# The prefix's decays are broadcast from ScalarE's DMA queue instead of SyncE's

## The edit

`load_carried`, with the same two transfers into `cp`, moves from SyncE's queue to ScalarE's. On SyncE it stood between the two halves of the own decays, right after the first; on ScalarE it is issued after `silu_conv(3)` and before the first tap of unit 4. The wait for the written decays moves with it.

```diff
--- before.py
+++ after.py
@@ -312,14 +312,6 @@
                 sp.dma_start(m[:, n * GROUPS // 2:(n + 1) * GROUPS // 2, :, :].rearrange("p d h t -> p (d h t)"),
                              decay_rows[0, heads, :].rearrange("h t -> (h t)").partition_broadcast(P)).then_inc(decays_in[n], 16)
 
-            def load_carried():
-                if unmet(sp, decays_out, 2 * 16):
-                    sp.wait_ge(decays_out, 2 * 16)
-                for a in range(2):
-                    heads = slice(a * HEADS // 2, (a + 1) * HEADS // 2)
-                    sp.dma_start(cp[HD * a:HD * a + HD, :, :].rearrange("p j t -> p (j t)"),
-                                 decay_rows[1, heads, :].rearrange("h t -> (h t)").partition_broadcast(HD)).then_inc(carried_in, 16)
-
             def load_wo(half):
                 tiles = slice(half * CT // 2, (half + 1) * CT // 2)
                 sp.dma_start(wo_sb[:, tiles, :], wo[half]).then_inc(loaded_wo[half], 16)
@@ -351,7 +343,6 @@
             load_gu(3)
             load_wz(1)
             load_decays(0)
-            load_carried()
             load_gu(2)
             load_decays(1)
             load_wo(0)
@@ -846,6 +837,14 @@
                 act.dma_start(decay_rows[1].rearrange("(a j) t -> j a t", a=2), decay_t[:, 1, :]).then_inc(decays_out, 16)
                 is_free(act.activation(carry[:], pb[:, 0:HEADS], ACT.Exp), "cum")
 
+            def load_carried():
+                if unmet(act, decays_out, 2 * 16):
+                    act.wait_ge(decays_out, 2 * 16)
+                for a in range(2):
+                    heads = slice(a * HEADS // 2, (a + 1) * HEADS // 2)
+                    act.dma_start(cp[HD * a:HD * a + HD, :, :].rearrange("p j t -> p (j t)"),
+                                  decay_rows[1, heads, :].rearrange("h t -> (h t)").partition_broadcast(HD)).then_inc(carried_in, 16)
+
             def place_bc():
                 pb = await_full(act, "sb")
                 made(act.activation(s_own[:], pb[:, 0:P], ACT.Copy), "sb_ready")
@@ -927,6 +926,7 @@
             gate_silu(0)
             silu_z(0)
             silu_conv(3)
+            load_carried()
             first_tap(4)
             place_eye()
             silu_conv("bc")
```

## The program it belongs to

```python
def step(h, inp):
    x_t, dt_t, B_t, C_t = inp
    dA = jnp.exp(A[None, :] * dt_t)
    dBx = dt_t[..., None, None] * x_t[..., None] * B_t[:, None, None, :]
    h = dA[..., None, None] * h + dBx
    y = jnp.einsum('bhps,bs->bhp', h, C_t) + D_param[None, :, None] * x_t
    return (h, y)
...
x = L0_attn_x
xn = _layernorm(x, axis=-1)
s = _L0_attn_ref(xn, ...)          # mamba2, then x + h, then the MLP
g = _silu(_L0_ffn_ref(xn, ...))    # 8 experts, top 2, and a shared one
x = x + s * g
```

## The kernel as it stood

| | |
|---|---|
| time, median of 3 runs | 84.64 us (84.61 to 84.65) |
| time of the profiled execution | 85.52 us |
| span of the slowest core (4), of all cores | 83.7 us, 81.3 to 83.7 us |
| busy: PE, DVE, ACT, POOL | 93%, 70%, 66%, 59% |
| packets' time in SyncE's queue (q1), in ScalarE's (q10), of 16 engines' span | 72.4%, 1.3% |
| `decay_rows` written by ScalarE's queue | issued 15.9 us, landed 22.96 us |
| `m`, first half: issued, to landing | 23.0 us, 10.8 us |
| `cp`: issued, to landing | 23.4 us, 11.4 and 14.5 us, the two issues 1.75 us together |
| `m`, second half: issued, to landing | 25.8 us, 17.2 us |
| ScalarE, first tap of unit 4 starts | 27.13 us |

### Its profile

The page is one execution under the profiler, slowest core; times in us unless marked ns, Lnnn a source line. Parts: engine busy times, 40 slices in busy tenths (PEclk is TensorE's granted clock), DMA queues, the critical chain, the costliest instruction groups (busy, mean ns, idle before and its releaser), DMA issues.

```text
span 83.7 us, 1473 instructions; the slowest of 8 cores (81.3 to 83.7 us)
## 1 busy us (share of the span) xinstructions
PE 77.8 (93%) x496; PEld 63.5 (76%) x496; DVE 58.2 (70%) x137; ACT 55.5 (66%) x127; POOL 49.6 (59%) x50
## 2 busy tenths in 40 slices
PE   6988998999999999959989999999999999999950
PEld 2346878869986999946857999688788988878940
DVE  0474726989894993893999989978355299644560
ACT  2323359599999988694955993399969099527300
POOL 1088229700529529296986999988991200899800
PEclk9999999999999999999999999999999999999998
DMA  1979999999999999999999999999994000000002
GB/s 13 225 202 237 319 330 299 332 326 344 350 331 325 309 160 196 194 184 394 418 340 291 340 346 328 351 325 348 317 329 196 12 0 0 0 0 8 0 0 63
DMA packets 4407, 19.01 MB, mean 227 GB/s; under 512 B 496, under 2 KB 1456, under 8 KB 3248
## 3 DMA queue, kind: packets, MB, share of 16 engines
q1 hardware_dynamic: 3872, 18.57, 72.4%
q10 hardware_dynamic: 528, 0.35, 1.3%
HBM read 18.75 MB, written 0.16 MB: 226 GB/s over the span
## 4 chain that ended last, share of the span: by engine, by line
PE 46%; DMA 35%; ACT 5%; SPq 4%; DVE 4%; issue 2%; ACTq 0%; DVEq 0%
DMA cp<-decay_rows 17%; DMA wx_sb<-in_wx 10%; PE bank L1226 8%; DMA decay_rows<-decay_t 8%; PE bank L1245 7%; PE bank L1169 6%; PE bank L1263 4%; PE bank L1207 4%; PE bank L1283 2%; PE bank L1181 2%; PE bank L1266 2%; ACT acc L734 2%; PE bank L1157 2%; PE bank L1197 2%; ACT wx_hi L822 2%
## 5 line engine op out<-in xcount | busy, mean ns | idle before, releaser
L384 DVE SCALAR_TENSOR_TENSOR acc<-bank,pack_b,acc 128x255 f32<-128x255 f32 (+2 forms) x36 | 14.8, 473 | 2.7 <-ACT acc L734 2.1
L1169 PE MATMUL bank<-wgu_sb,xr 128*128 128x352 f32 x40 | 12.9, 466 | 1.3 <-DVE acc L384 1.3
L1003 POOL TENSOR_TENSOR acc<-acc,last_tap 128x506 f32<-128x506 f32 x6 | 7.6, 1264 | 9.9 <-DVE acc L384 9.8
L1008 POOL TENSOR_TENSOR m<-m,s_own 128x512 f32<-128x512 f32 x8 | 10.1, 1275 | 2.4 <-DVE m L401 2.4
L1169 PEld LDWEIGHTS bank<-wgu_sb,xr 128*128 128x128 f32 x40 | 7.3, 190 | 5.0 <-DVE acc L384 1.7
L401 DVE TENSOR_TENSOR_SCAN m<-m,bank 128x512 f32<-128x512 f32 x8 | 9.6, 1210 | 1.7 <-DMA m<-decay_rows 1.7
L992 POOL TENSOR_TENSOR wx_lo<-wx_sb,wx_hi 128x256 fp32r<-128x256 f32 (+1 forms) x8 | 8.0, 1014 | 3.4 <-ACT wx_hi L822 3.3
L734 ACT ACTIVATE acc<-bank,pack_b 128x256 f32<-128x256 f32 x16 | 8.9, 570 | 1.2 <-POOL acc L1003 1.2
L1226 PE MATMUL bank<-wo_sb,cp 128*128 128x256 f32 x32 | 7.8, 382 | 0.0
L1157 PE MATMUL bank<-xrT,wz_sb 128*128 128x128 f32 x64 | 7.6, 275 | 0.0
L1157 PEld LDWEIGHTS bank<-xrT,wz_sb 128*128 128x128 f32 x64 | 7.5, 192 | 0.2
(11 more groups left out here) (152 smaller groups left out, 180.3 us busy)
## 6 DMA issues: line engine op xcount, KB each, us to landing
wgu_sb<-in_wgu SPq DMA_DIRECT2D x5, 704.0 KB, 15.7
wz_sb<-in_wz SPq DMA_DIRECT2D x2, 1024.0 KB, 16.2
m<-decay_rows SPq DMA_DIRECT2D x2, 1024.0 KB, 14.0
wo_sb<-in_wo SPq DMA_DIRECT2D x2, 1024.0 KB, 22.3
mi_sb<-in_mi SPq DMA_DIRECT2D x2, 1024.0 KB, 26.0
wd_sb<-in_wd SPq DMA_DIRECT2D x1, 1792.0 KB, 29.3
wx_sb<-in_wx SPq DMA_DIRECT2D x3, 512.0 KB, 9.6
cp<-decay_rows SPq DMA_DIRECT2D x2, 512.0 KB, 13.0
```

The costliest lines, as they stand in the source:

```text
L384: ins = dve.scalar_tensor_tensor(a, pb[:, jj * SEQ:jj * SEQ + SEQ - s], conv_w[:, tile, TAPS - 1 - s:TAPS - s], a, ALU.mult, ALU.add)
L1003: made(pool.tensor_tensor(place, place, last_tap_place(unit)[:, :, TAPS - 1:SEQ], ALU.add), "last_tap_ready")
L1008: made(pool.tensor_tensor(m[:, d, :, :], m[:, d, :, :], s_own[:].unsqueeze(1).to_broadcast([P, 4, P]), ALU.mult), "m_ready")
L1169: ins = pe.matmul(pb[:, 0:BLK], xnT[:, k, :], w[:, gu, k, :], start=(k == 0), stop=(k == KH - 1))
```

## Forecast, written ahead of the run

The prediction took m's first half as the last thing awaited where the change acts, with TensorE setting the end from 37.74 us. Its sum was 84.6 + 2.7 = 87.3 us, range 84.9 to 89.0 us.

## Measured

Slower: a run takes 5.6% more time than it did.

The kernel after the change took 90.23 us (median of 4 executions, 89.16 to 94.67) against 84.65 us: ratio 1.056, 95% interval 1.049 to 1.064. The change costs 5.6 us. In the execution of 94.67 us one die ran at a lower clock, and the ratio leaves it out. The profiled execution took 89.16 us (85.52 us before), so the two traces show 3.6 us of it.

What follows compares the result with a forecast made beforehand.

Steps and rivals of the forecast that it cites:

- the direction: Whole kernel: the change makes it slower, chance 0.77, against 0.13 faster and 0.10 within 0.2%.
- the one forecast: First half of m lands late beside cp, and the delay passes whole to the taps and TensorE: 2.7 us.
- two queues share engines that are full already: DMA engines, share 1.05 and 1.11: cp no longer follows m's first half but shares the engines with it.
- what could be won was small: VectorE's 1.44 us wait for cp before the prefix's product, of which TensorE could use only 0.25 us.
- which transfer pays for the sharing: m's first half, last awaited where the change acts, lands 1.3 to 4.2 us late beside cp.
- the middle, 2.7 us: Delay of m's first half taken between 1.3 us (324 GB/s) and 4.2 us (184 GB/s).
- `cp` was taken to be in by 38 us at the latest: At 184 GB/s for the pair, m's first half ends with cp, near 38 us.
- the upper bound of the delay: m's first half lands 4.2 us late, near 38 us instead of 33.8 us, if the pair keeps to 184 GB/s.
- ScalarE's part is small: Two issues, 1.75 us together on SyncE, delay unit 4's first tap; VectorE's idle 1.74 us before the scan absorbs that.

## Afterwards

### Why the prediction had the direction right and the size wrong

**The main cause.** `cp`, the prefix's decays, arrives late. The two traces show 3.6 of the 5.6 us: 2.6 us because the product with `cp` starts later on the slowest core, 1.0 us because TensorE then loses clock. The other 2.0 us are how far the two profiled executions lie from their medians, and no trace divides them. In one queue it stood ahead of the weights `gu(2)` and the second half of `m`, and had the engines to itself until it was in. On ScalarE's queue it shared them: on the slowest core, from 31 to 36 us, 0.59 MB of `cp` against 0.60 MB from SyncE's queue, from 36 to 41 us 0.39 MB against 0.78 MB. Its product started at 39.9 to 41.7 us instead of 36.0 to 39.1 us, TensorE stood idle up to 3.09 us behind `expert_block(3)`, and on five of eight cores its clock then fell, which costs 1.0 to 1.1 us more each time. Late issue is ruled out: issued at 27.5 us on SyncE's queue, in its old place, `cp` was in time and the kernel took 84.80 us, against 85.64 us for the kernel before on the same chip. The place is confirmed from the other side: with `cp` put behind `gu(2)` alone in SyncE's queue, its product started at 39.0 to 40.8 us and the profiled execution took 87.24 us, about 2 us more than before. And with SyncE's later loads held back until the first part of `cp` was in, `cp` on ScalarE's queue was in time on seven of eight cores. The time then was 88.92 us, only about half of the way back (ratio 1.029 instead of 1.056), since `m`'s first half came later there and the weights that were held back made ScalarE wait up to 4.7 us.

The direction was forecast right, but the loss came on another path than the one forecast; that the sign agreed is in part luck.

The Trainium skill, page "DMA: Bandwidth & Descriptors", section "Queues, rings and completion order", says that each DMA engine goes round-robin between the queues that have work for it, a whole packet from one before it switches. By that rule, the even split on core 7 from 31 to 36 us agrees (87 packets of ScalarE's queue, 98 of SyncE's); from 36 to 41 us it was 63 to 109 packets and 1 to 2 in bytes, which no run here explains.

**Right: two queues share engines that are full already, so the move adds no bandwidth.** While `cp` ran beside SyncE's transfers, from 31 to 41 us, core 7 moved 239 and 235 GB/s in the two halves at DMA shares of 1.02 and 1.01, and no core more than 308 GB/s: less than the 324 GB/s that the weights had alone before.

**Right: what could be won was small.** The prediction held that TensorE could use only 0.25 us of the wait for `cp`. Nothing was won.

**Wrong: which transfer pays for the sharing.** The prediction let `m`'s first half pay, 1.3 to 4.2 us, and put the middle, 2.7 us, into the sum. In the change that half paid nothing: the scan of it started at 31.5 to 32.4 us, before at 31.3 to 33.8 us, and ScalarE's queue had moved only 0.05 to 0.19 MB from 29 to 31 us, the last 2 us of that half. The overlap was reckoned from the slowest core, where that half landed at 33.8 us, and with ScalarE's transfer running from the issue on. The mechanism itself exists: with the issue moved up on ScalarE to 22.2 to 24.4 us, `m`'s first half came at 34.7 to 38.0 us and the kernel took 92.01 us.

**Wrong: `cp` was taken to be in by 38 us at the latest.** That counts only the 2 MB of `cp` and `m`'s first half. SyncE's queue does not stop there: `gu(2)` and the second half of `m` went on beside `cp`, 1.38 MB in the 10 us from 31 to 41 us, and `cp` landed at 41.6 us on the slowest core. The bytes account for it: 0.98 MB of `cp` were to go at 31 us, and its queue moved 0.59 and then 0.39 MB in 5 us each. The 38 us were also misread: before, the second part of `cp` was issued at 24.5 us and took 14.5 us, so it landed at 39.0 us, and the product started at 39.12 us. With that the upper bound of the delay is 5.2 us instead of 4.2 us and the middle 3.3 us, a sum of 87.9 us, still 2.3 us short.

**Left out: the clock.** The prediction counted idle time of TensorE and nothing for its clock. Core 7 ran at a granted clock of 0.52 from 43 to 45 us and of 0.63 from 45 to 47 us, behind its idle time, and sixteen matmuls took 1.98 us instead of 1.09 us. From the product with `cp` to the end, the five cores that lost clock needed 45.6 to 45.7 us and the three that kept it 44.6 to 44.7 us. With ten matmuls of constants put into the idle time, all eight kept their clock in the profiled execution and needed 44.6 us; the median of 90.20 us shows no gain, as `cp` came later and in two executions a core lost clock all the same. The Trainium skill, page "TensorE: Matmul & The Clock Gate", section "HAM oscillation — how this bites in real kernels", describes this: a wait for a DMA between matmuls lowers the clock, and the next ones start slow. The trace agrees, with 2.79 us of idle time ahead of the fall on core 5; core 2, idle 2.28 us, kept its clock. The length of the wait alone does not decide: with `cp` behind `gu(2)` in SyncE's queue a core idle for 3.08 us kept its clock.

**Right: ScalarE's part is small.** On core 7 its first tap of unit 4 started at 27.42 us instead of 27.17 us. The two issues, 0.49 and 0.62 us, ran from 26.2 us on, beside its computing, and not from 27.1 us as the prediction had it; on the other cores they began at 25.4 to 26.1 us.

### What to carry to other kernels

The place in a busy queue is a priority, and moving a transfer to another queue gives it away: count for it everything that the old queue will still issue until it lands, not only what stood ahead of it. The time from issue to landing says little about lateness when a queue is backed up; `cp` issued 4 us later in its old place landed in time. And a wait of some 3 us on an engine whose clock is granted should be priced with the clock it may lose, here 1.0 to 1.1 us. An experiment that holds a queue back delays all that stands behind the hold, and that cost has to be read off before its time is taken as an answer.

### What was not expected of the hardware

- From issue to landing `cp` took 10 to 15 us when issued near 23 us and 6 to 9 us when issued near 27.5 us in the same place of the queue: the landing stayed, the rest was waiting in line.
- The length of an idle time of TensorE did not tell whether its clock fell. After the change three cores idle for 2.08 to 2.28 us kept it and five idle for 2.59 to 3.09 us lost it. But with `cp` behind `gu(2)` in one queue a core idle for 3.08 us kept it, and with `cp` issued early on ScalarE's queue a core idle for 2.15 us lost it (granted clock 0.50 from 42 to 44 us). What decides is open.
- With the queues side by side bytes split evenly first (0.60 MB of SyncE's queue to 0.59 MB of ScalarE's on core 7) and 2 to 1 later (0.78 to 0.39 MB). Why the split changed is open.
